# Down projection of a mixture of experts in plain fp32 instead of three fp32r products, with a reordered first step

**Profile.** How to read it: one execution, slowest core, us unless ns; L and a number is a source line. 1 busy time by engine, 2 the same in 40 slices (tenths; PEclk the granted TensorE clock), 3 DMA queues, 4 the chain that set the end, 5 groups by cost and what they waited for, 6 DMA issues and landing times.

```text
span 697.1 us, 9361 instructions
## 1 busy us (share of the span) xinstructions
PE 634.1 (91%) x2952; PEld 447.2 (64%) x2952; DVE 558.9 (80%) x1653; ACT 375.3 (54%) x638; POOL 352.1 (51%) x351
## 2 busy tenths in 40 slices
PE   6749799899999999899999999989999998998986
PEld 4536566566766667576766767666666765676765
DVE  7889869899889988889789988889765977178644
ACT  3545446554576356554476555654566543564543
POOL 2497135555465444645466354744455434354543
PEclk9779789999999999999999999999999998999999
DMA  7021100000300030000300020000200010000100
GB/s 240 25 61 35 57 1 0 1 15 6 103 0 1 15 108 0 0 2 16 107 0 1 16 91 17 0 2 16 77 0 1 16 52 26 0 1 15 46 5 27
DMA packets 29649, 20.92 MB, mean 30 GB/s; under 512 B 2144, under 2 KB 27680, under 8 KB 29600
## 3 DMA queue, kind: packets, MB, share of 16 engines
q1 hardware_dynamic: 29600, 20.33, 9.3%
HBM read 11.93 MB, written 4.19 MB: 23 GB/s over the span
## 4 chain that ended last, share of the span: by engine, by line
PE 42%; DVE 37%; issue 8%; POOL 7%; ACT 3%; DVEq 0%; POOLq 0%
PE psAB L334 5%; DVE un L992 5%; PE psAB L336 4%; PE psAB L335 4%; DVE h L1025 4%; DVE hid L1218 4%; DVE gu L1209 3%; PE psCY L334 3%; PE psR L434 3%; PE psCY L534 3%; PE psCY L336 2%; PE psCY L335 2%; PE psR L363 2%; PE psR L472 2%; DVE st_x L981 2%
## 5 line engine op out<-in xcount | busy, mean ns | idle before, releaser
L906 POOL TENSOR_TENSOR hid_l<-hid,hid_h 128x512 fp32r<-128x512 f32 x143 | 186.0, 1303 | 234.9 <-ACT hid_h L771 234.4
L764 ACT ACTIVATE g<-psAB 128x512 f32<-128x512 f32 x128 | 76.0, 594 | 109.4 <-PE psAB L336 108.4
L1209 DVE TENSOR_TENSOR gu<-psAB,g 128x512 f32<-128x512 f32 x128 | 87.7, 685 | 57.9 <-ACT g L764 43.1
L771 ACT ACTIVATE hid_h<-hid 128x512 fp32r<-128x512 f32 (+1 forms) x144 | 90.4, 628 | 69.9 <-DVE hid L1218 62.7
L334 PE MATMUL psAB<-h_h,w_h 128*128 128x512 f32 x256 | 114.5, 447 | 1.3 <-DVE gu L1209 1.2
L336 PE MATMUL psAB<-h_l,w_h 128*128 128x512 f32 x256 | 102.6, 401 | 0.0
L335 PE MATMUL psAB<-h_h,w_l 128*128 128x512 f32 x256 | 102.5, 400 | 0.0
L1218 DVE TENSOR_TENSOR hid<-psCY,gu 128x512 f32<-128x512 f32 x128 | 87.6, 685 | 8.2 <-PE psCY L534 6.2
L334 PE MATMUL psCY<-hid_h,w_h 128*128 128x512 f32 (+1 forms) x144 | 61.3, 426 | 10.6 <-POOL hid_l L906 10.0
L334 PEld LDWEIGHTS psAB<-h_h,w_h 128*128 128x128 f32 x256 | 49.1, 192 | 25.2 <-DVE gu L1209 7.5
L534 PE MATMUL psCY<-combT,sel 128*128 128x512 f32 x128 | 58.1, 454 | 7.0 <-DVE hid L1218 4.8
(11 more groups left out here) (238 smaller groups left out, 1255.6 us busy)
## 6 DMA issues: line engine op xcount, KB each, us to landing
xa<-in_x SPq DMA_DIRECT2D x16, 256.0 KB, 3.8
xb<-in_x SPq DMA_DIRECT2D x16, 256.0 KB, 4.3
Xo<-X SPq DMA_DIRECT2D x8, 512.0 KB, 3.2
out<-o SPq DMA_DIRECT2D x16, 256.0 KB, 2.3
X<-in_w1T SPq DMA_DIRECT2D x1, 512.0 KB, 4.8
Xo<-in_w3T SPq DMA_DIRECT2D x1, 512.0 KB, 5.6
gu<-in_w2T SPq DMA_DIRECT2D x1, 512.0 KB, 6.3
y<-in_sel SPq DMA_DIRECT2D x1, 512.0 KB, 5.4
```

What stands on the lines that cost most here:

```text
L764: act.activation(g[:, n % 2, :], psA[:, :], ACT.Silu).then_inc(silu_done, 1)
L771: act.activation(hid_h[rows, n % 3, :], hid[rows, n % 3, :], ACT.Copy).then_inc(hid_hi, 1)
L906: pool.tensor_tensor(hid_l[:, n % 3, :], hid[:, n % 3, :], hid_h[:, n % 3, :].bitcast(F32), ALU.subtract).then_inc(hid_lo, 1)
L1209: dve.tensor_tensor(gu[:, n % 2, :], psB[:, :], g[:, n % 2, :], ALU.mult).then_inc(gu_ready, 1)
```

**Old kernel.**

| what | before |
|---|---|
| time, median of 3 runs | 698.1 us (697.93 to 699.08) |
| time of the profiled execution | 698.87 us |
| its span in the profile | 697.1 us |
| mean granted TensorE clock | 0.961 |
| busy: TensorE, VectorE, ScalarE, GpSimd | 634.1, 558.9, 375.3, 352.1 us |
| chain that ended last: TensorE, VectorE, issue, GpSimd, ScalarE | 42%, 37%, 8%, 7%, 3% |
| 350 to 430 us, busy: TensorE, VectorE, ScalarE, GpSimd | 77.08, 70.48, 46.67, 43.56 us |

**Task.**

```python
def _L0_ffn_ref(x, gate_w, gate_bias, w1, w2, w3, ws1, ws2, ws3):
    ...
    h1 = jnp.einsum('td,eid->tei', xf, w1)
    h3 = jnp.einsum('td,eid->tei', xf, w3)
    h = jax.nn.silu(h1) * h3
    y = jnp.einsum('tei,edi,te->td', h, w2, comb)
    z = jax.nn.silu(xf @ ws1.T) * (xf @ ws3.T) @ ws2.T
    return (y + z).reshape(Bx, Sx, D)

h = _layernorm(x, axis=-1) * (1 + ca) + sa
x = x + ga * _L0_attn_ref(h, ...)
h = _layernorm(x, axis=-1) * (1 + cb) + sb
x = x + gb * _L0_ffn_ref(h, ...)
```

**Change tried.** The weights w2 are loaded as they are, with no parts, and the down projection is one fp32 matmul of w2 and hid. The rounding of hid on ScalarE (c_hi) and the subtraction on GpSimd (c_lo, and the last one on VectorE) are gone, and w2 is no longer split at the start. The rounding of h2T (a_h2hi) goes from VectorE to ScalarE. In the first step u and h of step 1 are made by VectorE and no longer by ScalarE and GpSimd, u1 of step 1 by ScalarE in four pairs of tiles between the gelus and no longer by VectorE, the first load of xb is issued ahead of the load of xa, GpSimd makes hb after the gated sums, and the split of f1 is taken in three parts. gate_rows moves ahead of h of step m in the MLP slot. Hunks with only names of semaphores and the removed functions `split` and `c_lo` of VectorE are shown in part.

```diff
@@ -94,8 +94,7 @@
         w3_l = sb("w3_l", [P, UNITS, P], F32R)
-        w2_h = sb("w2_h", [P, ALLU, P], F32R)
-        w2_l = sb("w2_l", [P, ALLU, P], F32R)
+        w2 = sb("w2", [P, ALLU, P])
@@ -149,8 +148,6 @@
         hid = sb("hid", [P, 3, W])
-        hid_h = sb("hid_h", [P, 3, W], F32R)
-        hid_l = sb("hid_l", [P, 3, W], F32R)
         y = sb("y", [P, W])
@@ -252,7 +248,7 @@
-        raw_w1, raw_w3, raw_w2 = X, Xo, gu
+        raw_w1, raw_w3 = X, Xo
         raw_f1 = g
@@ -270,15 +266,13 @@
                 (ob_row[:, :], "o_b_row"), (gb_row[:, :], "gate_b_row")]
-        MOE = [(flat(raw_w1), "w1T"), (flat(raw_w3), "w3T"), (raw_w2[:, :, :].rearrange("p a b -> p (a b)"), "w2T"),
-               (raw_sh[:, 0, 0:P], "ws13T"), (raw_sh[F:P, 1, 0:P], "ws2T"), (f2[:, :, :].rearrange("p a b -> p (a b)"), "f2_wT"),
+        MOE = [(flat(raw_w1), "w1T"), (flat(raw_w3), "w3T"), (w2[:, 0:UNITS, :].rearrange("p a b -> p (a b)"), "w2T"),
+               (raw_sh[:, 0, 0:P], "ws13T"), (w2[F:P, UNITS, :], "ws2T"), (f2[:, :, :].rearrange("p a b -> p (a b)"), "f2_wT"),
                (gate_w[:, :], "gate_wT"), (lower[:, :], "lower"), (raw_sel, "sel")]
         SPLITS = [(w[:, 0:UNITS, :].rearrange("p a b -> p (a b)"), l[:, 0:UNITS, :].rearrange("p a b -> p (a b)"), raw)
-                  for w, l, raw in ((w1_h, w1_l, flat(raw_w1)), (w3_h, w3_l, flat(raw_w3)),
-                                    (w2_h, w2_l, raw_w2[:, :, :].rearrange("p a b -> p (a b)")))]
-        SPLITS += [(w1_h[:, UNITS, :], w1_l[:, UNITS, :], raw_sh[:, 0, 0:P]),
-                   (w2_h[F:P, UNITS, :], w2_l[F:P, UNITS, :], raw_sh[F:P, 1, 0:P])]
+                  for w, l, raw in ((w1_h, w1_l, flat(raw_w1)), (w3_h, w3_l, flat(raw_w3)))]
+        SPLITS += [(w1_h[:, UNITS, :], w1_l[:, UNITS, :], raw_sh[:, 0, 0:P])]
@@ -305,12 +299,13 @@
             def iteration(c, s, p, m):
+                if c is None:
+                    load_x(xb, xb_in, s)
                 if m is not None:
                     load_x(xa, xa_in, m)
-                if s is not None:
-                    if not (isinstance(s, int) and s == 0):
-                        sp.wait_ge(xg_ready, 2 * s)
+                if s is not None and c is not None:
+                    sp.wait_ge(xg_ready, 2 * s)
                     load_x(xb, xb_in, s)
@@ -535,19 +530,15 @@
                 q, uu = unit(c, n)
-                pe.wait_ge(hid_hi, 2 * ALLU * c + n + 1)
-                if c == LAST and n == 2 * ALLU - 1:
-                    pe.wait_ge(hid_lo_last, 1)
-                else:
-                    pe.wait_ge(hid_lo, 2 * ALLU * c + n + 1)
+                pe.wait_ge(hid_ready, 2 * ALLU * c + n + 1)
                 if n == ALLU:
                 rows = slice(0, P) if uu < UNITS else slice(F, P)
-                product(psY[:, :], w2_h[rows, uu, :], w2_l[rows, uu, :], hid_h[rows, n % 3, :], hid_l[rows, n % 3, :],
-                        start=(n % ALLU == 0), stop=(n % ALLU == ALLU - 1)).then_inc(w2_ps, 1)
+                pe.matmul(psY[:, :], w2[rows, uu, :], hid[rows, n % 3, :], start=(n % ALLU == 0),
+                          stop=(n % ALLU == ALLU - 1)).then_inc(w2_ps, 1)
@@ -678,10 +669,6 @@
-            def m_norm(m, q):
-                act.wait_ge(shift_done["x"], m + 1)
-                normalise(u, xa, "x", q).then_inc(u_ready, 1)
             def modulation_copies(first, last):
@@ -697,6 +684,17 @@
                 normalise(u1, h, "h", q).then_inc(u1_ready, 1)
+            def p_norm_tiles(p, first):
+                act.wait_ge(shift_done["h"], p + 1)
+                act.wait_ge(kT_ready, 2 * p)
+                act.wait_ge(qT_ready, 2 * p)
+                for k in (first, first + 1):
+                    last = act.activation(u1[:, k // TILES, k % TILES, :], h[:, k // TILES, k % TILES, :], ACT.Identity,
+                                          scale=rstd["h"][:, k:k + 1], bias=shift["h"][:, k:k + 1])
+                if first % TILES:
+                    last.then_inc(u1_ready, 1)
@@ -747,6 +745,10 @@
+            def a_h2hi(s, q):
+                act.wait_ge(h2_ready, 2 * s + q + 1)
+                act.activation(h2_h[:, q, :], h2T[:, q, :], ACT.Copy).then_inc(h2hi, 1)
             def a_tanh(s):
@@ -760,15 +762,12 @@
                 act.wait_ge(w1_ps, 2 * ALLU * c + n + 1)
+                if c or n >= 2:
+                    act.wait_ge(hid_ready, 2 * ALLU * c + n - 1)
                 if uu < UNITS:
                     act.activation(g[F:P, n % 2, :], shared_bank(c, q)[0:F, :], ACT.Silu).then_inc(silu_done, 1)
-            def c_hi(c, n):
-                act.wait_ge(hid_ready, 2 * ALLU * c + n + 1)
-                rows = slice(0, P) if unit(c, n)[1] < UNITS else slice(F, P)
-                act.activation(hid_h[rows, n % 3, :], hid[rows, n % 3, :], ACT.Copy).then_inc(hid_hi, 1)
@@ -789,8 +788,6 @@
             act.activation(sel[:, :, :].rearrange("p u m -> p (u m)"), raw_sel, ACT.Copy).then_inc(s_sel, 1)
-            for q in range(2):
-                m_norm(1, q)
             tables_of(ACT.Gelu)
@@ -798,8 +795,8 @@
                             a_gelu(s, i)
-                            if i == 1 and c is not None:
-                                c_hi(c, n - 1)
+                            if c is None and i in (3, 4, 6, 7):
+                                p_norm_tiles(p, 2 * (3, 4, 6, 7).index(i))
                             if i == (6 if c is not None else 5):
@@ -808,13 +805,8 @@
                             c_y(c, 0)
-                        hi_first = n % ALLU in (MLP_SLOT + 1, UNITS) and not (c == LAST and n > ALLU)
-                        if c is not None and 1 <= n <= 2 * ALLU and hi_first:
-                            c_hi(c, n - 1)
                         if c is not None and 1 <= n < 2 * ALLU:
                             c_silu(c, n)
-                        if c is not None and 1 <= n <= 2 * ALLU and not hi_first and n != 5:
-                            c_hi(c, n - 1)
                     if p is not None and n == 0 and c is not None:
@@ -822,8 +814,6 @@
                         p_u1T(p, 1)
-                    if c is not None and n == 4:
-                        c_hi(c, n)
                     if s is not None and n == 5:
@@ -838,7 +828,13 @@
                     if s is not None and n == 12:
+                        if c is None:
+                            a_h2hi(s, 0)
                         a_tanh(s)
+                        if c is not None:
+                            a_h2hi(s, 0)
+                    if c is not None and n == (2 if c == LAST else 1):
+                        a_h2hi(c, 1)
                     if p is not None and n == 17:
@@ -872,14 +868,6 @@
-            def m_scale(m, q):
-                pool.wait_ge(u_ready, 2 * m + q)
-                pool.tensor_tensor(u[:, q, :, :], u[:, q, :, :], modrow(ROW_CA, m, q), ALU.mult).then_inc(u_scaled, 1)
-            def m_shift(m, q):
-                pool.wait_ge(u_scaled, 2 * (m - 1) + q + 1)
-                pool.tensor_tensor(h[:, q, :, :], u[:, q, :, :], modrow(ROW_SA, m, q), ALU.add).then_inc(h_ready, 1)
             def p_hb(s, p, q):
@@ -899,12 +887,6 @@
                 pool.tensor_tensor(h2_l[:, q, :], h2T[:, q, :], h2_h[:, q, :].bitcast(F32), ALU.subtract).then_inc(h2lo, 1)
-            def c_lo(c, n):
-                pool.wait_ge(hid_hi, 2 * ALLU * c + n + 1)
-                pool.tensor_tensor(hid_l[:, n % 3, :], hid[:, n % 3, :], hid_h[:, n % 3, :].bitcast(F32),
-                                   ALU.subtract).then_inc(hid_lo, 1)
@@ -923,16 +905,11 @@
             split_lo(1)
-            for q in range(2):
-                m_scale(1, q)
-                m_shift(1, q)
                         inv_std("x1", s)
-                    if c is not None and 1 <= n <= 2 * ALLU - (c == LAST):
-                        c_lo(c, n - 1)
                     if m is not None and n == MLP_SLOT and c is not None:
@@ -944,9 +921,6 @@
                             pool.wait_ge(s_wlo, len(SPLITS))
-                            p_hb(s, p, 0)
-                            p_hb(s, p, 1)
-                            inv_std("h", 1)
                         if s % 2 == 0:
@@ -954,6 +928,9 @@
                         if c is None:
+                            inv_std("h", 1)
+                            p_hb(s, p, 0)
+                            p_hb(s, p, 1)
                             inv_std("x", m)
@@ -1128,10 +1105,6 @@
                 normalise(un, X, "X", 0).then_inc(u3_ready, 1)
-            def a_h2hi(s, q):
-                dve.wait_ge(h2_ready, 2 * s + q + 1)
-                dve.tensor_copy(h2_h[:, q, :], h2T[:, q, :]).then_inc(h2hi, 1)
@@ -1192,12 +1165,6 @@
-            def c_lo(c, n):
-                dve.wait_ge(hid_hi, 2 * ALLU * c + n + 1)
-                dve.tensor_tensor(hid_l[:, n % 3, :], hid[:, n % 3, :], hid_h[:, n % 3, :].bitcast(F32),
-                                  ALU.subtract).then_inc(hid_lo_last, 1)
             def c_gu(c, n):
@@ -1225,10 +1192,6 @@
```

(42 more changed lines are left out.)

**Outcome.** The edit saved 2.3% of the run time.

| what | before | after |
|---|---|---|
| time, median | 698.1 us (697.93 to 699.08) | 682.17 us (681.29 to 683.17) |
| ratio, 95% interval | | 0.9773 (0.9757 to 0.9789) |
| span of the profiled execution | 697.1 us | 681.4 us |
| busy: TensorE, VectorE, ScalarE, GpSimd | 634.1, 558.9, 375.3, 352.1 us | 644.9, 518.4, 299.7, 159.9 us |
| mean granted TensorE clock | 0.961 | 0.958 |

The kernel is 15.9 us (2.3%) faster. The page of the kernel after: the chain that ended last, then groups (busy us, mean ns, idle before, releaser), which answer to the earlier trace rows.

What follows compares the result with a forecast made beforehand. The prediction took TensorE to set the pace in the steady steps, busy for 77.08 of 80 us. Its terms, +24 - 10.6 - 15 - 5 - 6, sum to about -12 us, giving 686 us, range 667 to 704 us.

Steps and rivals of the forecast that it cites:

- a longer down projection on TensorE: Down projection: one plain fp32 matmul takes 0.86 us against 0.69 us for three fp32r passes, 144 units, about +24 us.
- no wait for the low part of hid: Ahead of the down projection: TensorE no longer waits 10.6 us for the low part.
- VectorE freed from GpSimd: VectorE's 128x128 instructions, stretched by GpSimd's work, give back some 30 us, of which 15 us on TensorE's waits.
- silus no longer behind ScalarE's copies: On ScalarE: a silu no longer queues behind a rounded copy, saving about 5 us.
- the first step and the last unit: Run's ends: fewer splits in the first step, no copy and subtraction before the last unit's matmul; about 6 us saved.
- The main trade: Whole kernel: TensorE's longer down projection, about +24 us, stands against four savings; about -12 us in sum.
- The rival: VectorE's long instructions are long for themselves, waits move, the longer matmul counts in full: about 706 us; chance of slower 0.25.

Runs made afterwards that it cites:

- the new order alone: Kernel after with three fp32r products and the splits of hid and w2 put back; new first step, gate rows and h2T rounding stay: 698.0 us, ratio 1.0008.

**Why the prediction was right, and what it sized wrongly.**

The forecast was 686 us, 12 us faster, by a sum of five terms: a longer down projection on TensorE (+24 us), no wait for the low part of hid (-10.6), VectorE freed from GpSimd (-15), silus no longer behind ScalarE's copies (-5), and the first step and the last unit (-6). The time was 682.2 us after 698.1 us, 15.9 us faster. The main trade was seen rightly. That the total came so near is in part luck: two errors of the sum, a longer matmul put 7 us too dear and 5 us for the silus that are not there, stand against each other.

**Main cause.** The gain comes from dropping the split of hid: GpSimd's subtraction no longer holds up VectorE (13 to 18 us), and TensorE no longer waits for the low part and for the split of w2 (15 us); the longer matmul takes 17 us of that back. The down projection alone gives 683.7 us from the old kernel; the new order alone leaves 698.0 us. Taken apart by runs that change one thing at a time, from the old form of the down projection (698.0 us, new order) to the new one (682.2 us):

| step | time | difference |
|---|---|---|
| three products with the real split, new order | 698.0 us | |
| three products of constant tiles: TensorE waits for neither copy nor subtraction, which are done on constant data, and w2 is not split | 683.3 us | -14.7 us |
| the same, without the copies and subtractions | 665.5 us | -17.8 us |
| plain fp32 in place of three products: the kernel after | 682.2 us | +16.7 us |

So the kernel is faster although TensorE's work grew, from 634.1 to 644.9 us busy: 32.5 us of what GpSimd's work and the waits cost went away for 16.7 us of longer matmuls.

**TensorE's longer matmul: right in kind, sized too large.** A plain fp32 matmul of 128x512 was put at 0.86 us against 0.69 us for three fp32r products, and the trace after shows 0.85 us. What failed was to let all 144 x 0.17 = 24 us count. Measured are 16.7 us: in a middle step 2.1 us of 3.1. Only the last step, in which TensorE has little beside the units, paid 3.1 us in full.

**The wait for the low part and the last unit: right; the first step: wrong.** 10.6 us were forecast for the wait, and 6 us for the first step and the last unit. The wait is gone: the idle time ahead of the down projection's first matmul, nearly all of it ended by GpSimd, fell from 10.6 us to 0.1 us. Within the new order, the three terms together measure 14.7 us, about 5 us in the first step, 5 us in the last and 0.5 us in most of the middle ones. The run's end is clear: from the last hid to its last y the kernel before took 2.5 us (copy, subtraction, three products), and the one after takes 1.3 us. The timeline before, of the last unit:

```profile
688.98 0.69 DVE L1218 TENSOR_TENSOR hid<-psCY,gu 128x512 f32<-128x512 f32 x1
689.71 0.63 ACT L771 ACTIVATE hid_h<-hid 128x512 fp32r<-128x512 f32 x1 [1.10 <-DVE hid L1218]
...
690.37 0.69 DVE L1198 TENSOR_TENSOR hid_l<-hid,hid_h 128x512 fp32r<-128x512 f32 x1 [0.69 <-ACT hid_h L771]
...
692.19 0.69 ACT L775 ACTIVATE y<-psCY,modc 128x512 f32<-128x512 f32 x1 [1.85 <-PE psCY L336]
```

and after:

```profile
674.47 0.69 DVE L1185 TENSOR_TENSOR hid<-psCY,gu 128x512 f32<-128x512 f32 x1
...
676.48 0.69 ACT L774 ACTIVATE y<-psCY,modc 128x512 f32<-128x512 f32 x1 [2.91 <-PE psCY L540]
```

But the first step did not get shorter by the change. Its routing ended at 86.9 us, 2.0 us later than the 84.9 us of the kernel before. With the old order it ended at 84.9 us with the split of w2 and at 86.5 us without; with the new order, at 91.7 us with it and at 86.9 us without. So dropping the split saved time only where the new order had made the step longer. From 30 to 40 us the granted clock was 1.00 in the kernel before and 0.52 to 0.59 in the other three, each in one profiled execution; whether this is the cause stays open. The sum had no term for the new place of gate_rows (a small part of VectorE's list that clamps gates), which saved 1.5 to 2.1 us in each of three middle steps with the old down projection; the later first step took that back, so that the new order alone left 698.0 us.

**VectorE freed from GpSimd: right, and named by the wrong row.** 15 us was forecast, and 30 us less work for VectorE. Idle subtractions on GpSimd, which nobody waits for, made the new kernel 13.1 us slower and the three products, with idle copies as well, 17.8 us slower; VectorE's busy time rose from 518.4 to 555.3 us with the subtractions alone. The prediction read this from h (the normalised and scaled tokens), at 715 ns against 345 ns for u. That row hardly moved, to 644 ns. Its median was 344 ns before and is 346 ns after: the mean comes from 20 of 56 that take over 500 ns before, and 19 of 64 after. All of these meet GpSimd's products and sums for xg, which stay, and in the kernel before not one long h met a subtraction of the split. In the kernel after, VectorE and then GpSimd:

```profile
356.57 5.30 DVE L1002 SCALAR_TENSOR_TENSOR h<-u,rstd_x,modr 128x128 f32<-128x128 f32 x4 [2.82 <-issue]
```

```profile
356.44 1.27 POOL L879 TENSOR_TENSOR xg<-x,modr 128x512 f32<-128x512 f32 x1
357.79 1.28 POOL L885 TENSOR_TENSOR xg<-xg,xb 128x512 f32<-128x512 f32 x1
359.03 1.35 POOL L879 TENSOR_TENSOR xg<-x,modr 128x512 f32<-128x512 f32 x1
360.46 1.27 POOL L885 TENSOR_TENSOR xg<-xg,xb 128x512 f32<-128x512 f32 x1
```

Four h take 5.30 us beside four instructions of GpSimd of about 1.3 us each. What did move are other instructions that had met the subtractions: in the routing penalty from 934 to 172 ns and one ge from 864 to 283 ns, the normalised tokens un of the second and third norm from 759 and 553 to 527 and 343 ns, and the queries qT from 1277 to 679 ns. All but the un of the second norm lie between the end of a step's MLP and the end of its routing, and there the middle steps became shorter (36.9 us before, 34.8 us after, in the steps in which no gate rows are made).

**The silus behind the copies: wrong.** 5 us was forecast; a copy for each unit, put back on ScalarE and waited for by nobody, left the time at 681.8 us. ScalarE waits for TensorE far longer than a copy lasts: 171.6 us of idle time ahead of the silus end with TensorE's up projection.

**The rival.** The slower outcome, 706 us, needed VectorE's long instructions to be long for themselves. The timelines deny it: gt, a comparison in the routing, takes 1.28 us in each of the seven executions that meet an idle subtraction of GpSimd, and 0.29 us without.

**On the mechanism.** A memset of 0.95 us on GpSimd for each unit, in place of the subtraction of 1.29 us, gave 684.9 us instead of 695.3 us. It left gt at 293 ns, although seven of eight gt ran within a memset, and h at 644 ns; four un in a row still took 2.58 us where the kernel after has 1.12 us and the subtractions gave 3.06 us. The Trainium skill, SBUF — State Buffer, section "SBUF: two separate sides", tells of a port pair that VectorE and GpSimd share, held by one of them for a whole instruction, which a VectorE instruction with two SBUF inputs contests only against a GpSimd one that reads SBUF. The trace agrees in both parts: gt ends 0.15 us after the subtraction that it met, each time, and a memset does not touch it.

What stays open: whether the 10.4 us between memset and subtraction are wholly the stretched instructions, or in part GpSimd's fuller list, since the memset was a quarter shorter; and what makes the first step later, since its parts were not run singly.

**What to carry to other kernels.**

Price the parts of a split into high and low on every engine: here three fp32r products were 0.17 us cheaper for TensorE than one plain fp32 matmul and dearer for the kernel, since the low part's subtraction held up VectorE and its result held up TensorE. When GpSimd has long work beside VectorE, look at the spread of VectorE's instructions of one form, not at their mean: which of them is long tells which work of GpSimd it met, and whether the change removes that work. Take the group's busy time too, since the records of two instructions that are held up together overlap and the mean counts the wait twice. A longer instruction of the pacing engine is paid in full only in the stretches in which that engine has no waits: here 3.1 us in the last step and 2.1 us in a middle one.

**What was not expected of the hardware.**

A VectorE instruction that met GpSimd's subtraction lasted until that one was over: gt takes 293 ns alone and 1280 ns in seven of its eight executions beside subtractions of 1.29 us.

In one middle step of the kernel after, TensorE waited 2.40 us for a late un, and the matmuls behind the wait are slow. The un are late because four of them take 5.05 us beside GpSimd's work for hb and xg, where four take about 1.1 us in the steps in which they meet none:

```profile
496.57 5.05 DVE L969 TENSOR_SCALAR un<-x,mv_x,rstd_x 128x128 f32<-128x128 f32 x4
```

```profile
501.67 1.97 PE L358 MATMUL psR<-ident,un 128*128 128x128 f32 x8 [2.40 <-DVE un L969]
503.43 1.72 PE L540 MATMUL psCY<-hid,w 128*128 128x512 f32 x2
```

The plain fp32 matmul has 1.72 us here and 1.02 us elsewhere, and the granted clock of the stretch from 497.0 to 520.1 us is 0.93, where it is 1.00 in the stretches around it; from 502 to 504 us it is 0.50, the lower of its two levels (1.2 GHz), and from 505 us 1.00 again. From the end of the routing to the end of the MLP this step took 45.8 us. With idle copies on ScalarE the same part had a wait of 2.38 us, a clock of 1.00, and 44.2 us; with idle memsets on GpSimd it had neither wait nor fall and took 42.0 us. So the late instruction of VectorE cost about 2.2 us by the wait and 1.6 us more by the clock.

A GpSimd memset held up the one-input instruction un and left the two-input ones gt and h alone, which a subtraction holds up.
